# Gathers of a routed expert layer: spread thinly over the blocks, then released by the shared expert's progress

## The chip, the core and the metric

The kernel runs on one core of a Trainium2 chip. The metric is the device time of one execution in microseconds; lower is better. A core has five engines that run their own instruction streams and meet at semaphores: TensorE (PE; its weight loads are listed as PEld), VectorE (DVE), ScalarE (ACT), GpSimd (POOL) and SyncE (SP, which here only issues transfers). An indirect DMA, whose row addresses come from a table in memory, is issued by GpSimd.

## The reference, cut to what matters

Input x is 32 sequences of 128 tokens with 128 features. A gated cross-attention layer is added to it; then a mixture of experts:

```python
x = x + tanh(g_xattn) * cross_attention(layernorm(x), ctx)      # 16 heads of 8
n = layernorm(x)
shared = gelu(n @ sW1 + sb1) @ sW2 + sb2                        # 128 -> 512 -> 128, every token
w = softmax(n @ gW + gb)                                        # 15 experts
top3, which = top_k(w, 3)
routed = sum_k top3[k] * (gelu(n @ rW1[which_k] + rb1) @ rW2[which_k] + rb2)   # 128 -> 256 -> 128
x = x + tanh(g_ffn) * (shared + routed + n)
```

All is float32; the gelu is the exact one.

## The kernel before, in words

The 32 sequences are tiles of 128 tokens, and four tiles make a group; there are NG = 8 groups (GB = 4 tiles each) and two halves of four groups (HALF = 4). K = 3 experts are chosen for each token, so a group has GB * K = 12 pairs of tile and choice.

The program has three stages.

1. Attention, tile by tile. Beside it the router works out for each token and choice a row in a DRAM buffer ordered by expert, and GpSimd scatters the normalised tokens there, 128 rows per indirect DMA (L551).
2. Blocks. NU = 76 blocks of 256 rows, NB = 38 for each half, all of one expert each. For block u: SP loads the rows (L412) and the expert's pack of weights (L423, four buffers); TensorE turns them (L1451), ScalarE copies them out (L787, `xs_hi_ready`), VectorE makes the remainder (L1029) and stages the first layer's weights (L1041); TensorE runs layer 1 (L1461 to L1463), ScalarE the gelu (L795), TensorE layer 2 (L1471), VectorE adds the bias (L1049, `y_ready`) and SP stores the result to DRAM (L499, `rows_out`).
3. Shared expert and return. For each group j = 0 to 7, TensorE turns the normalised tokens (L1563), runs layer 1 in four chunks (L1574 to L1576, `s_l1`, one count per chunk) and layer 2 (L1586, `s_l2`, one count per group). Layer 1 of group j+1 is issued ahead of layer 2 of group j. ScalarE copies (L827) and does four gelus per group (L840, `s_gelu`). VectorE makes the remainder (L1235) and adds the shared result to the tokens in two steps (L1242, L1246).

What stands around the change is the way back of the routed rows. GpSimd gathers them with indirect DMAs (`gather(n)`, L618): number n is group j = n // 12 and one of its twelve tile-and-choice pairs, 128 rows of 512 bytes each, 96 gathers in all. Each group has a buffer of its own (`back[j]`). Gather 0 waits for the addresses and for all stores of the first half's blocks (L611 to L613); gather 48, the first of the second half, does the same for the second half, that is, for the store of the last block. GpSimd works through its list strictly in order. In the block stage the gathers are released by `xs_hi_ready`: one in each block from u = NB + 4 = 42 to 75, two in those with u % 3 == 0. After the last block the rest follow with no wait between them but that of gather 48.

VectorE adds a group's gathered rows, times their gates, to the tokens: `combine(i, k)` (L1178, three times four steps) waits for all twelve gathers of group i and for the shared result of i. The combines stand in VectorE's list behind `add_shared(j)`, group i behind j in a tuple of tuples (L1254): groups 0 to 5 behind j = 0 to 5, group 6 behind j = 7. The last group is done tile by tile (`combine_last`, L1167). SP stores a group when it is combined (L517), the last group tile by tile (L520).

Of the kernel before, what the change touches and what calls it, by code (L numbers as in the profile page):

```python
# [17 lines left out]
def flamingo_kernel(nc, x, ctxT, g_xattn, g_ffn, wqT, wkT, wvT, woT, w1_chunks, b1_cols, sW2, packs, b2, sb2,  # L18
# [11 lines left out]
    GB = 4  # L30
    NG = B // GB
# [5 lines left out]
    CR, CS = 2, 4  # L37
    K = 3
# [5 lines left out]
    NB = BT * K // BLK + E - 1  # L44
    NU = 2 * NB
# [16 lines left out]
    with ExitStack() as ctx:  # L62
# [3 lines left out]
        def sem(name):  # L66
            return ctx.enter_context(nc.semaphore(name))
# [219 lines left out]
        xs_hi_ready = sem("xs_hi_ready")  # L287
# [8 lines left out]
        s_l1 = sem("s_l1")  # L296
        s_gelu = sem("s_gelu")
        s_l2 = sem("s_l2")
# [225 lines left out]
        def _(pool):  # L524
# [79 lines left out]
            def gather(n):  # L604
                j, m = divmod(n, GB * K)
                half = j // HALF
                if n == 0:
                    pool.wait_ge(st_done, B * HG)
                    pool.wait_ge(av_done, B)
                if n % (HALF * GB * K) == 0:  # L610
                    pool.wait_ge(back_step, half * 8 + 8)  # L611
                    for q in range(NY):
                        pool.wait_ge(rows_out[q], 16 * len(range(q, NB * (half + 1), NY)))  # L613
                if j < NG - 1:
                    k, b = divmod(m, GB)
                else:
                    b, k = divmod(m, K)
                nc.gpsimd.indirect_dma_start(back[j][:, k * GB + b, :], None, yd[half][:, :],  # L618
                                             bass.IndirectOffsetOnAxis(ap=back_row[:, j, b * K + k:b * K + k + 1], axis=0)).then_inc(back_in[j] if j < NG - 1 else last_in[b], 16)

            def pow_logits(r, first, end):
                pool.wait_ge(route_step, r * ROUTE + 4)
                ins = nc.gpsimd.tensor_tensor(expd[:, first:end], euler[:].unsqueeze(2).broadcast_to([P, end - first, E + K]), shifted[:, first:end], ALU.pow)  # L623
                if end == GB:
                    ins.then_inc(soft_exp, 1)

            later = [(NG - 3, m) for m in range(1, GB * K)] + [(r, m) for r in (NG - 2, NG - 1) for m in range(GB * K)]
            for u, (r, m) in enumerate(later):
# [8 lines left out]
                    pow_logits(NG - 1, 0, GB // 2)  # L637
                if u == 13:
                    pow_logits(NG - 1, GB // 2, GB)
            given = 0  # L640
            for u in range(NB + 4, NU):
                pool.wait_ge(xs_hi_ready, u + 1)
                for n in range(given, given + (2 if u % 3 == 0 else 1)):
                    gather(n)
                given = n + 1
            for n in range(given, NG * GB * K):
                gather(n)

        @block.scalar
# [200 lines left out]
        def _(dve):  # L850
# [319 lines left out]
            def combine(j, k):  # L1170
                dve.wait_ge(back_in[j], GB * K * 16)
                if k == 0:
                    dve.wait_ge(s_added, j + 1)
                else:
                    dve.wait_ge(combined, j * K + k)
                for b in range(GB):
                    t = j * GB + b
                    ins = nc.vector.scalar_tensor_tensor(x_all[:, t, :], back[j][:, k * GB + b, :], gate_of[:, t, k:k + 1], x_all[:, t, :],  # L1178
                                                         ALU.mult, ALU.add)
                ins.then_inc(combined, 1)  # L1180
# [52 lines left out]
            def trail_shared(j):  # L1233
                dve.wait_ge(s_hi_ready, j + 1)
                nc.vector.tensor_tensor(s_lo[j % 2], psum[:, j % 2, :], s_hi[j % 2].bitcast(F32), ALU.subtract).then_inc(s_lo_ready, 1)  # L1235

            def add_shared(j):
                dve.wait_ge(s_l2, j + 1)
                if j >= 1:
                    dve.wait_ge(s_added, j)  # L1240
                group = slice(j * GB, (j + 1) * GB)
                nc.vector.tensor_tensor(mixed, psum[:, 4 + j % 2 * 2, :].rearrange("p (b d) -> p b d", b=GB), xn2_all[:, group, :], ALU.add).then_inc(s_mixed, 1)  # L1242
                dve.wait_ge(s_mixed, j + 1)
                if j == 0:
                    dve.wait_ge(base_added, NG)
                nc.vector.scalar_tensor_tensor(x_all[:, group, :], mixed, tanh_g[:, 1:2], x_all[:, group, :], ALU.mult, ALU.add).then_inc(s_added, 1)  # L1246
# [3 lines left out]
            for j in range(NG):  # L1250
                if j + 2 < NG:
                    trail_shared(j + 2)
                add_shared(j)
                for i in ((0,), (1,), (2,), (3,), (4,), (5,), (), (6,))[j]:  # L1254
                    for k in range(K):
                        combine(i, k)
            for b in range(GB):
# [403 lines left out]
```

## Time and profile before

| | |
|---|---|
| median of 3 runs | 440.97 us (438.98 to 441.24) |
| the profiled execution | 441.24 us |
| its span, first to last instruction | 439.4 us |
| PE, DVE, ACT, POOL busy | 87%, 71%, 62%, 60% of the span |
| mean granted TensorE clock | 0.967 of full speed |
| gathers L618 | 96, 0.94 us median |

The span is what the rows' times refer to: 0 is its start. "Idle before" in a row is the time its engine stood still ahead of it, and the arrow names what it waited for last. "Issue" is time in which the engine waited for nothing that the profile shows. For GpSimd, a gather's busy time is the making of its transfer; the rows arrive later.

### The profile page before, as it was taken

Reading aid. Unit: us, or ns where it says so; the run is one execution under the profiler, and the core shown is the slowest. Engines: PE = TensorE matmul, PEld = TensorE weight load, DVE = VectorE, ACT = ScalarE, POOL = GpSimd, SP = SyncE. Lnnn points to the kernel's source line nnn. Section 1 sums busy time; section 2 is a strip of 40 time slices with the busy share of each in tenths; the row PEclk is TensorE's granted clock in tenths of the full one; section 3 lists DMA queues with packets and bytes.
Section 4 is the critical chain, followed back from the end, with each engine's and each line's share of the span. In section 5 each row is a group of like instructions: output and inputs, shape, how many; then the busy total and the mean of one; then the engine's idle time right before and its main releaser. Section 6 shows DMA issues by size and latency. Waiting matters only on the chain.

```text
span 439.4 us, 12038 instructions
## 1 busy us (share of the span) xinstructions
PE 381.7 (87%) x3870; PEld 338.4 (77%) x3870; DVE 310.7 (71%) x1016; ACT 273.5 (62%) x609; POOL 262.0 (60%) x248
## 2 busy tenths in 40 slices
PE   3289999898989899989999897799899989999940
PEld 2267878687877788878899896688898988989940
DVE  5655777888788878786769775577676663477862
ACT  4248888897888787778656454455565656453500
POOL 8900220376768667665978876106576655777772
PEclk9859999999999999999999899999999999999995
DMA  4549775455555435454677688668888883233332
GB/s 139 138 116 237 233 207 143 143 146 182 138 146 151 139 120 171 139 159 157 194 230 217 189 240 257 207 203 227 255 244 238 247 237 103 53 101 97 78 78 68
DMA packets 67975, 74.35 MB, mean 169 GB/s; under 512 B 10468, under 2 KB 59236, under 8 KB 67912
## 3 DMA queue, kind: packets, MB, share of 16 engines
q1 hardware_dynamic: 59304, 56.84, 44.4%
q0 software_dynamic: 6800, 14.46, 11.7%
q10 hardware_dynamic: 1808, 2.28, 1.6%
q8 instruction: 32, 0.52, 0.5%
q14 instruction: 31, 0.25, 0.2%
HBM read 43.68 MB, written 29.29 MB: 166 GB/s over the span
## 4 chain that ended last, share of the span: by engine, by line
PE 43%; POOL 14%; DMA 10%; DVE 9%; issue 9%; SPq 8%; ACT 4%; ACTq 1%; DVEq 0%; POOLq 0%
POOL k_heads L618 8%; PE psum L1337 7%; PE psum L1471 7%; PE psum L1354 5%; PE psum L1317 3%; DMA xn<-in_packs 3%; POOL expd L623 3%; PE psum L1461 3%; POOL q_stack L618 2%; SPq L412 2%; PE psum L1463 2%; PE psum L1462 2%; SPq L423 2%; PE psum L1365 2%; PE psum L1451 2%
## 5 line engine op out<-in xcount | busy, mean ns | idle before, releaser
L551 POOL DMA_INDIRECT rows_by_expert<-xn_all,row_of x96 | 95.1, 990 | 45.3 <-issue 16.0
L618 POOL DMA_INDIRECT k_heads<-outs_by_block,back_row x60 | 57.7, 961 | 26.2 <-issue 14.9
L703 ACT ACTIVATE probs<-psum 77x512 f32<-77x512 f32 x128 | 68.8, 588 | 6.4 <-PE psum L1337 4.9
L893 DVE TENSOR_REDUCE max_cols<-psum 128x4 fp32r<-128x312 f32 x128 | 55.4, 474 | 8.5 <-PE psum L1317 8.5
L1461 PE MATMUL psum<-q_parts,w_ring 128*128 128x256 f32 x152 | 49.2, 324 | 11.6 <-ACT probs L795 9.1
L1337 PE MATMUL psum<-q_stack,k_heads 128*77 128x128 f32 x512 | 54.2, 244 | 1.0 <-ACT q_stack L695 0.7
L1337 PEld LDWEIGHTS psum<-q_stack,k_heads 128*77 128x77 f32 x512 | 44.0, 151 | 13.1 <-issue 5.3
L1041 DVE CAST w_ring<-w 128x512 fp32r x76 | 35.8, 471 | 23.6 <-issue 17.9
L787 ACT ACTIVATE q_parts<-psum 128x256 fp32r<-128x256 f32 x76 | 29.1, 384 | 30.0 <-PE psum L1451 27.0
L1317 PE MATMUL psum<-k_heads,q_stack 128*128 128x312 f32 x128 | 36.5, 361 | 11.2 <-DMA q_stack<-q_parts 7.9
L1029 DVE TENSOR_TENSOR q_parts<-psum,q_parts 128x256 fp32r<-128x256 f32 x76 | 31.9, 421 | 17.2 <-ACT q_parts L787 15.3
L1462 PE MATMUL psum<-q_parts,w_ring 128*128 128x256 f32 x152 | 42.7, 281 | 0.0
L1463 PE MATMUL psum<-q_parts,w_ring 128*128 128x256 f32 x152 | 42.7, 281 | 0.0
L1461 PEld LDWEIGHTS psum<-q_parts,w_ring 128*128 128x128 f32 x152 | 28.9, 190 | 16.4 <-issue 12.7
L618 POOL DMA_INDIRECT v_pad<-outs_by_block,back_row x24 | 23.4, 974 | 29.9 <-DMA outs_by_block<-probs 18.8
L1049 DVE TENSOR_TENSOR probs<-psum,probs 128x256 f32<-128x256 f32 x76 | 32.0, 421 | 7.5 <-PE psum L1471 5.0
L1354 PE MATMUL psum<-probs,v_pad 128*32 128x128 f32 x1024 | 34.6, 276 | 0.9 <-DVE rank L989 0.9
L1354 PEld LDWEIGHTS psum<-probs,v_pad 128*32 128x32 f32 x1024 | 26.0, 109 | 7.4 <-issue 4.9
L1317 PEld LDWEIGHTS psum<-k_heads,q_stack 128*128 128x128 f32 x128 | 20.6, 198 | 13.6 <-issue 8.7
L1451 PE MATMUL psum<-ident_sb,w_raw 128*128 128x128 f32 x152 | 29.7, 279 | 1.2 <-DMA w_raw<-rows_by_expert 1.1
L1586 PEld LDWEIGHTS psum<-w_shared,probs 128*128 128x128 f32 x256 | 29.7, 192 | 0.6
L1586 PE MATMUL psum<-w_shared,probs 128*128 128x128 f32 x256 | 29.7, 275 | 0.0
(170 smaller groups left out, 956.2 us busy)
## 6 DMA issues: line engine op xcount, KB each, us to landing
w_raw<-rows_by_expert SPq DMA_DIRECT2D x76, 128.0 KB
outs_by_block<-probs SPq DMA_DIRECT2D x76, 128.0 KB
q_stack<-q_split SPq DMA_DIRECT2D x21, 256.0 KB
k_heads<-k_split SPq DMA_DIRECT2D x90, 39.0 KB
rows_by_expert<-zeros SPq DMA_DIRECT2D x24, 128.0 KB, 4.3
q_split<-q_parts SPq DMA_DIRECT2D x6, 512.0 KB
k_split<-k_parts SPq DMA_DIRECT2D x8, 312.0 KB, 2.7
xn<-in_packs SPq DMA_DIRECT2D x19, 129.0 KB
```

Source lines behind the costliest of these rows:

```text
L551: nc.gpsimd.indirect_dma_start(xd[:, :], bass.IndirectOffsetOnAxis(ap=row_of[:, r, m:m + 1], axis=0), xn2_all[:, r * GB + m // K, :], None ...
L618: nc.gpsimd.indirect_dma_start(back[j][:, k * GB + b, :], None, yd[half][:, :], bass.IndirectOffsetOnAxis(ap=back_row[:, j, b * K + k:b * ...
L703: nc.scalar.activation(probs[0:KV, n % 2, hg * 512:(hg + 1) * 512], st_ps[hg % 2][0:KV, :], ACT.Exp, scale=SCALE).then_inc(exp_done, 1)
L893: nc.vector.tensor_reduce(max_cols[:, n % 2, hg * HQ:(hg + 1) * HQ], s_ps[hg % 2][:, 0:HQ * KP].rearrange("q (h k) -> q h k", h=HQ), AX.X, ...
L1317: nc.tensor.matmul(s_ps[hg % 2][:, 0:HQ * KP].rearrange("q (h k) -> q h k", h=HQ), q_stack[:, g % 2, hg, b * S:(b + 1) * S], k_heads[:, g ...
L1337: ins = nc.tensor.matmul(st_ps[hg % 2][0:KV, hh * S:(hh + 1) * S], k_heads[:, g % 2, hg, hh, b, 0:KV], q_stack[:, g % 2, hg, b * S:(b + 1) ...
L1354: ins = nc.tensor.matmul(a_ps[c * 32:(c + 1) * 32, half * S:(half + 1) * S], v_pad[:, g % 2, at:at + 32], probs[:, n % 2, h * S:(h + 1) * ...
L1451: ins = nc.tensor.transpose(psum[:, u % 2, c * P:(c + 1) * P], x_rows[u % NX][:, c, :], ident_sb[:])
L1461: nc.tensor.matmul(ps, w1_now[u % NX][:, 0, c, :], xs_hi[u % 2], start=True, stop=False)
L1462: nc.tensor.matmul(ps, w1_now[u % NX][:, 0, c, :], xs_lo[u % 2], start=False, stop=False)
L1463: nc.tensor.matmul(ps, w1_now[u % NX][:, 1, c, :], xs_hi[u % 2], start=False, stop=True).then_inc(l1_done, 1)
L1586: ins = nc.tensor.matmul(psum[:, 4 + j % 2 * 2, b * P:(b + 1) * P], hid_s[j % 2][:, c, b * P:(b + 1) * P], w2_shared[:, c, :], start=c == ...
```

## The change

Two places change. In GpSimd's list, each block from u = 42 to 75 releases exactly one gather (34 in all), and of the remaining 62 the first 40 get a wait of their own: five per shared group j, on the first and third chunk of layer 1, the second and fourth gelu and the end of layer 2 of group j. In VectorE's list, the combines of groups 2 to 6 stand behind later shared groups.

```diff
-            given = 0
-            for u in range(NB + 4, NU):
-                pool.wait_ge(xs_hi_ready, u + 1)
-                for n in range(given, given + (2 if u % 3 == 0 else 1)):
-                    gather(n)
-                given = n + 1
-            for n in range(given, NG * GB * K):
+            in_blocks = NU - NB - 4
+            for n in range(in_blocks):
+                pool.wait_ge(xs_hi_ready, NB + 4 + n + 1)
+                gather(n)
+            for n in range(in_blocks, NG * GB * K):
+                j, part = divmod(n - in_blocks, 5)
+                if j < NG:
+                    pool.wait_ge((s_l1, s_l1, s_gelu, s_gelu, s_l2)[part], (j * CS + 1, j * CS + 3, j * CS + 2, j * CS + 4, j + 1)[part])
                 gather(n)
...
-                for i in ((0,), (1,), (2,), (3,), (4,), (5,), (), (6,))[j]:
+                for i in ((0,), (1,), (), (2,), (3,), (), (4,), (5, 6))[j]:
                     for k in range(K):
                         combine(i, k)
```

## Rows read from the trace of the kernel before

**Rows 1.** The chain that ended last, from the page: by engine, by line.

```profile
PE 43%; POOL 14%; DMA 10%; DVE 9%; issue 9%; SPq 8%; ACT 4%; ACTq 1%; DVEq 0%; POOLq 0%
POOL k_heads L618 8%; PE psum L1337 7%; PE psum L1471 7%; PE psum L1354 5%; PE psum L1317 3%; DMA xn<-in_packs 3%; POOL expd L623 3%; PE psum L1461 3%; POOL q_stack L618 2%; SPq L412 2%; PE psum L1463 2%; PE psum L1462 2%; SPq L423 2%; PE psum L1365 2%; PE psum L1451 2%
```

**Rows 2.** GpSimd's timeline, gathers: start, us, what, idle before.

```profile
299.02 0.96 POOL L618 DMA_INDIRECT v_pad<-outs_by_block,back_row  x1 [0.30 <-issue]
300.28 0.94 POOL L618 DMA_INDIRECT v_pad<-outs_by_block,back_row  x1 [0.30 <-ACT q_parts L787]
301.53 0.94 POOL L618 DMA_INDIRECT v_pad<-outs_by_block,back_row  x1 [0.30 <-issue]
...
367.08 0.94 POOL L618 DMA_INDIRECT k_heads<-outs_by_block,back_row  x1 [0.31 <-issue]
370.51 0.94 POOL L618 DMA_INDIRECT k_heads<-outs_by_block,back_row  x1 [2.49 <-DMA outs_by_block<-probs]
...
392.97 1.45 POOL L618 DMA_INDIRECT k_heads<-outs_by_block,back_row  x1 [0.30 <-issue]
...
430.35 0.94 POOL L618 DMA_INDIRECT q_stack<-outs_by_block,back_row  x1 [0.30 <-issue]
```

**Rows 3.** The chain that ended last, in order of time, its end: start, us, what.

```profile
430.35 3.38 DMA q_stack<-outs_by_block,back_row
433.75 0.36 DVE x_all L1167
...
434.52 0.35 DVE x_all L1167
```

**Rows 4.** VectorE's timeline: the step that waits for each shared layer 2.

```profile
378.51 0.69 DVE L1242 TENSOR_TENSOR v_pad<-psum,xn_all 128x512 f32<-128x512 f32 x1 [4.90 <-PE psum L1586]
...
385.32 0.69 DVE L1242 TENSOR_TENSOR v_pad<-psum,xn_all 128x512 f32<-128x512 f32 x1 [0.62 <-PE psum L1586]
...
412.54 0.69 DVE L1242 TENSOR_TENSOR v_pad<-psum,xn_all 128x512 f32<-128x512 f32 x1 [1.00 <-PE psum L1586]
...
418.92 0.69 DVE L1242 TENSOR_TENSOR v_pad<-psum,xn_all 128x512 f32<-128x512 f32 x1 [1.17 <-PE psum L1586]
...
422.49 0.69 DVE L1242 TENSOR_TENSOR v_pad<-psum,xn_all 128x512 f32<-128x512 f32 x1 [2.09 <-PE psum L1586]
```

**Rows 5.** Windows: length, busy (count) of PE, PEld, DVE, ACT, POOL; clock, DMA, GB/s.

```profile
370.00:422.00 52.00, 52.00 (x370) 47.80 (x369) 34.37 (x92) 24.75 (x38) 39.30 (x41) 1.00 0.31 81
```

**Rows 6.** ScalarE's timeline, the first shared gelus.

```profile
369.67 2.73 ACT L840 ACTIVATE probs<-psum,b1c 128x512 f32<-128x512 f32 x4 [1.35 <-PE psum L1576]
```

**Rows 7.** Timeline of all engines: two engines wait for one L787.

```profile
336.69 0.38 ACT L787 ACTIVATE q_parts<-psum 128x256 fp32r<-128x256 f32 x1
337.10 0.42 DVE L1029 TENSOR_TENSOR q_parts<-psum,q_parts 128x256 fp32r<-128x256 f32 x1 [1.14 <-ACT q_parts L787]
337.34 0.94 POOL L618 DMA_INDIRECT k_heads<-outs_by_block,back_row  x1 [1.08 <-ACT q_parts L787]
```

**Rows 8.** VectorE's timeline, one combine of twelve steps.

```profile
414.13 3.63 DVE L1178 SCALAR_TENSOR_TENSOR x_all<-k_heads,gate_of,x_all 128x128 f32<-128x128 f32 x12
```

**Rows 9.** Block stage: a window; then waits of PE, ACT (total, times, longest).

```profile
297.00:367.00 70.00, 65.43 (x561) 63.65 (x561) 46.50 (x109) 40.80 (x103) 45.22 (x47) 1.00 0.82 236
...
PE psum L1461 <- ACT probs L795: 4.2, 4, 1.6
...
ACT probs L795 <- DMA xn<-in_packs: 5.0, 3, 2.4
```

**Rows 10.** The page: GpSimd's DMA queue (packets, MB, share); the scatters' group.

```profile
q0 software_dynamic: 6800, 14.46, 11.7%
...
L551 POOL DMA_INDIRECT rows_by_expert<-xn_all,row_of x96 | 95.1, 990 | 45.3 <-issue 16.0
```

**Rows 11.** Windows of L787 alone: length, busy (one per block), clock, DMA, GB/s.

```profile
235.00:297.00 62.00, 9.98 (x26) 0.97 0.71 216
299.70:363.00 63.30, 12.24 (x32) 1.00 0.84 243
```

## The prediction

> **What bounds the kernel now.** I read the kernel from its end backwards. The chain of waits on the page [rows 1] puts 8% and 3% of the span on GpSimd's gathers (L618), so the question is where those shares lie. GpSimd's timeline answers it [rows 2]: the last gather starts at 430.35, and 48 gathers run from 370.51 with nothing between them but the 0.30 us that every one has in front of it, whoever was late. That is one start per (430.35 - 370.51) / 47 = 1.273 us; the undisturbed ones stand 1.25 us apart (0.94 busy and 0.30), and a few are busy for longer, up to 1.45. What is left behind the last gather is short and serial [rows 3]: 3.38 us until its rows have landed, three VectorE steps that end at 434.87, the last store. From the last gather's start to the end of the span it is 439.4 - 430.35 = 9.05 us. TensorE is done before that: its last shared layer ends at about 422.5, where VectorE's last L1242 begins [rows 4]. It is also full up to then, 52.00 busy of 52 us at a granted clock of 1.00 [rows 5]. So the tail has two bounds side by side, TensorE until 422.5 and GpSimd until 431, and **the second decides the end**. Gather 48 cannot start sooner than about 370: it is the first of the second half, and it waits 2.49 us for the last block's store [rows 2].
>
> **What the change does to the count.** Before, the block stage releases one gather per block for 34 blocks (u = 42 to 75) and a second one in each of the 12 blocks with u % 3 == 0: 46, and two more (46 and 47) follow before the store. The timeline shows just these 48 before 370.51. After, 34 are released in the blocks, so 62 are left for the tail instead of 48 behind the store. Removed from the block stage: 12 gathers, or 14 counted up to the store. Added to GpSimd: a wait before each of the gathers 34 to 73.
>
> **The added waits, one by one.** For shared group j the five gathers wait for the first and third matmul group of layer 1, the second and fourth gelu, and the end of layer 2. Gather 34 + 5j + 4 waits for s_l2 >= j + 1. TensorE issues layer 1 of group j+1 ahead of layer 2 of group j, so when layer 2 of j is done, the first four waits of group j+1 are met, or nearly: these four run back to back and the fifth stands until the next layer 2. VectorE's L1242 waits for the same semaphore and shows when it comes [rows 4]: 378.51, 385.32, then every 6.8 us to 412.54, then 418.92 and 422.49 (eight rows, of which five stand). Five gathers take 5 x 1.25 = 6.25 us, or 6.36 at the mean of 1.273, against 6.8: so the waits bind, and GpSimd stands still for some 0.5 us per group. Gather 34 can start at about 369.9 (the gelu that waits for the same first group starts at 369.67 [rows 6]), 38 at 378.7, 43 at 385.5, and so on; 63 at 412.8; 68 waits for the seventh layer 2. GpSimd's own reaction to a semaphore is longer than VectorE's: on one and the same L787 (ends 337.07) VectorE starts at 337.10 and GpSimd at 337.34 [rows 7], 0.24 us later. So gather 68 starts at 418.92 + 0.24 = 419.16. The five before it end just in time (412.78 + 5 x 1.273 = 419.15). The waits of 69 to 72 are met by then, 73's (422.49) by its turn at 425.5. In the block stage, gathers with a wait already met stand 1.25 apart too (299.02, 300.28, 301.53 in [rows 2]), so a met wait costs nothing.
>
> **The sum.** 68 to 95 are 28 gathers, 27 starts: 27 x 1.273 = 34.4 us (33.7 at 1.25). The last starts at 419.16 + 34.4 = 453.5 instead of 430.35: **+23.2 us**. What is queued behind a waiting gather is only the next gather; who waits for these is VectorE in the combines.
>
> **The moved combines.** Group 2 goes from j = 2 to 3, 3 to 4, 4 to 6, and 5 and 6 stand behind the last shared group. A combine of twelve steps takes 3.63 us [rows 8] and each needs its twelve gathers landed. Gather 35 (group 2) is in at some 374, needed at 400; 47 starts at 385.5 + 4 x 1.25 = 390.5, needed at 407; 59 starts at 407.2, needed at 420. None makes VectorE wait ahead of TensorE, which has never waited for VectorE in this stretch [rows 5]. Group 5 (gather 71) lands at about 426, group 6 (gather 83) starts at 438.3, lands near 441 and is combined by 445; the last group's sets of three are done one by one as their gathers land. So VectorE is idle again when gather 95 lands, and the 9.05 us behind the last gather stay. I price the combines and the SP stores that wait for them at 0; if VectorE's work did stand behind the last gather, a whole 3.63 would be added.
>
> **What the block stage gets back.** Everything above hangs on when the blocks end, and 12 gathers fewer may let them end sooner. From 297 to 367 TensorE is busy 65.43 of 70 us with the DMA engines at 0.82 [rows 9]; it waits 4.2 us for L795, and L795 in turn for the weight packs' transfers: for one of the four buffers alone, ScalarE waits 5.0 us [rows 9]. Upper bound: all of TensorE's gap goes, 70 - 65.43 = 4.6 us. In between, from the queue's row [rows 10]: 192 indirect transfers of 64 KB are 12.58 of q0's 14.46 MB, and 11.7% of 439.4 us is 51.4, so one of them occupies the 16 engines for 51.4 x 0.87 / 192 = 0.23 us, and 12 for 2.8 us. Lower bound: with gathers in the stretch the blocks aren't slower than without, 32 L787 in 63.3 us (1.98 each) against 26 in 62 us (2.38 each) in the stretch before it [rows 11], so the gain can be 0. Nearest is that last row, and I take 1.0.
>
> The Trainium skill says (DMA: Bandwidth & Descriptors, SWDGE vs HWDGE vs iDMA) that software-made and hardware-made descriptors feed different queues inside each DMA engine, which serves them in turn. By that rule a gather takes turns from the very pack transfers that ScalarE waits for, and the full 2.8 us would come back: 461.6 instead of 463.4. The pace of the blocks in the trace doesn't bear it out, as said, so I stay near the row.
>
> **Total.** +23.2 - 1.0 = +22.2. The profiled execution took 441.24 us (span 439.4 and 1.84 around it), so 441.24 + 22.2 = 463.4. The median of the runs is 440.97, 0.27 below: **463.2**.
>
> **Rivals.**
> (a) The waits don't bind, GpSimd runs from gather 34 to 95 without a stop: 369.9 + 61 x 1.273 = 447.6 for the last start, +17.2, less 1.0 for the blocks: 457.2 by the median. For it: only the margin per group of 0.4 us is small. Against it: 38 can't pass 378.5, and each later stop stands on a row of [rows 4]. Chance 0.05.
> (b) The block stage gets the whole of its gap back: +23.2 - 4.6 = +18.6, 459.6. For it: the packs' waits. Against it: the pace above, and a shortage of packs comes from their own 129 KB each. Chance 0.08.
> (c) Not slower: relief of the DMA engines in the blocks pays for all. It decides from 23 us on, and TensorE, which does the same work at a clock of 1.00 either way, has 4.6 us of gap there. That it reaches further would need a cost of the gathers in the rows and shared layers that the trace doesn't show; it would come out at 441 or less. Chance 0.03.
> (d) A semaphore wait costs GpSimd its 0.24 us each time, met or not, or late combines hold the end: five waits are 1.2, one combine 3.6: 464.4 to 466.8. Chance 0.09.
> My forecast has the remaining 0.75. Its own spread is small: 0.7 us for the gathers' pace, 1 to 2 for the blocks, and runs of this kernel lie 2.3 us apart. The range goes from 459.5, where (b) is, to 466.0, inside (d). About 0.5% (2.2 us) is what can be told from no change. Slower 0.96; of the rest, faster 0.02 and within 0.02.
>
> **What would show it.** In the profile after: 34 gathers before the last block's store, and gather 48 (the fifth of j = 2) near 392, not 370; a stop of about 4 us before gather 38, then one before every fifth gather, 0.4 to 0.9 us each, until 419; then 28 without one, and the last at 452 to 454, 30 us behind TensorE's end; VectorE waiting for gathers at the end; TensorE's end moved by the blocks' gain and nothing else (421 to 422.5). I would be wrong if TensorE ended more than 3 us sooner, if the gathers stood under 1.25 us apart in the tail, or if the last gather started before 449.

## The result, and the profile after

| | before | after |
|---|---|---|
| median (range) | 440.17 us (438.98 to 441.24, 4 runs) | 464.42 us (464.15 to 465.46, 4 runs) |
| profiled execution's span | 439.4 us | 463.6 us |
| last gather starts | 430.35 | 454.47 |
| TensorE's last layer 2 ends, about | 422.5 | 423.9 |
| mean granted clock | 0.967 | 0.936 |

The ratio is 1.0559, 95% interval 1.0526 to 1.0590: 5.6% slower. 463.2 had been forecast. Some executions of any kernel here fall in a slower state, over 1.5% above its fastest; ratios leave them out, medians and ranges do not. Most of the fall in the mean granted clock is the longer tail, in which TensorE has nothing to do: the clock is 0.50 from 440 to 463 us.

GpSimd's timeline of the changed kernel (start, us, what, idle before) answers to [rows 2]:

```profile
364.58 0.95 POOL L618 DMA_INDIRECT k_heads<-outs_by_block,back_row  x1 [1.11 <-ACT q_parts L788]
371.27 0.95 POOL L618 DMA_INDIRECT k_heads<-outs_by_block,back_row  x1 [5.74 <-PE psum L1577]
372.67 0.95 POOL L618 DMA_INDIRECT k_heads<-outs_by_block,back_row  x1 [0.45 <-PE psum L1577]
...
375.17 0.95 POOL L618 DMA_INDIRECT k_heads<-outs_by_block,back_row  x1 [0.30 <-ACT probs L841]
380.17 0.94 POOL L618 DMA_INDIRECT k_heads<-outs_by_block,back_row  x1 [4.05 <-PE psum L1587]
...
386.98 0.94 POOL L618 DMA_INDIRECT k_heads<-outs_by_block,back_row  x1 [0.86 <-PE psum L1587]
...
420.57 0.95 POOL L618 DMA_INDIRECT k_heads<-outs_by_block,back_row  x1 [0.42 <-PE psum L1587]
421.82 1.07 POOL L618 DMA_INDIRECT k_heads<-outs_by_block,back_row  x1 [0.30 <-issue]
...
454.47 0.94 POOL L618 DMA_INDIRECT q_stack<-outs_by_block,back_row  x1 [0.30 <-issue]
```

One reads the tail's structure from the last column. Gather 33 is the last of the block stage (364.58). GpSimd then stands still for 5.74 us until the first shared matmul group is done, and for 4.05 until the first layer 2; after that it stands still once in five gathers, 0.86 us at 386.98 and 0.42 at 420.57. Between those stops, from gather 38 on, a gather with a wait of its own that is already met has the same 0.30 in front of it as one without. From 420.57 on nothing stops it: 27 starts in 33.90 us, 1.256 each.

VectorE's timeline of the changed kernel, the steps that answer to [rows 4] and [rows 8]:

```profile
420.34 0.69 DVE L1243 TENSOR_TENSOR v_pad<-psum,xn_all 128x512 f32<-128x512 f32 x1 [4.89 <-PE psum L1587]
...
427.04 3.62 DVE L1179 SCALAR_TENSOR_TENSOR x_all<-k_heads,gate_of,x_all 128x128 f32<-128x128 f32 x12 [0.30 <-DMA k_heads<-outs_by_block,back_row]
442.00 3.62 DVE L1179 SCALAR_TENSOR_TENSOR x_all<-k_heads,gate_of,x_all 128x128 f32<-128x128 f32 x12 [11.33 <-DMA k_heads<-outs_by_block,back_row]
...
457.19 1.12 DVE L1168 SCALAR_TENSOR_TENSOR x_all<-q_stack,gate_of,x_all 128x128 f32<-128x128 f32 x3 [2.84 <-DMA q_stack<-outs_by_block,back_row]
```

VectorE is no longer paced by TensorE at the end: it stands still for 11.33 us until group 6 has landed.

Windows of the changed kernel (columns as in [rows 5]), the block stage and the shared stage:

```profile
297.00:367.00 70.00, 66.73 (x557) 64.89 (x556) 48.23 (x108) 42.36 (x106) 32.72 (x34) 0.98 0.77 222
367.00:422.00 55.00, 54.03 (x380) 49.41 (x379) 29.61 (x74) 26.20 (x40) 33.53 (x36) 1.00 0.25 68
```

Against [rows 9], 34 gathers stand in the block stage instead of 47, and the DMA engines' share falls from 0.82 to 0.77. TensorE's idle time falls from 4.6 to 3.3 us, and yet the shared stage does not begin sooner.

**A step that no view of the chain shows.** The chain's last steps [rows 3] end with VectorE at 434.87 before and 458.32 after, and the span ends 4.6 and 5.2 us later. The last store has landed 1.6 us behind VectorE's end, both times; what fills the rest is the program's closing line, L62. Of the kernel before (count, ns, first and last start):

```profile
L62 POOLq DRAIN  x1: 23092/23092/23092, 416.1 to 416.1; - x1
...
L62 SPq DRAIN  x1: 7/7/7, 436.6 to 436.6; - x1
L62 SPq EVENT_SEMAPHORE  x1: 17/17/17, 439.4 to 439.4; - x1
```

and of the changed kernel:

```profile
L62 POOLq EVENT_SEMAPHORE  x2: 17/17/17, 463.4 to 463.5; - x2
L62 POOLq DRAIN  x1: 22900/22900/22900, 440.4 to 440.4; - x1
...
L62 SPq DRAIN  x1: 7/7/7, 460.1 to 460.1; - x1
```

GpSimd's DRAIN is taken up by its queue while gathers are still running, and it ends at 416.1 + 23.09 = 439.2 before and 440.4 + 22.90 = 463.3 after: 8.9 us behind the start of the last gather, both times. SyncE, whose last store has landed, is ready at 436.6 before and at 460.1 after, and waits. So some 2.6 us of the span's end before, and 3.3 after, belong to GpSimd and to nothing in the chain of landing, combine and store.

### The profile page after: what moved, and what is told of

It is laid out like the page before. It is cut to its first block, busy times and chain, and to the rows that moved or that the text cites. A ratio compares the mean times of both kernels' runs of the same rounds, so it can differ in the third digit from the quotient of the medians.

```text
span 463.6 us, 12039 instructions
## 1 busy us (share of the span) xinstructions
PE 383.8 (83%) x3870; PEld 339.9 (73%) x3870; DVE 311.7 (67%) x1016; ACT 274.1 (59%) x609; POOL 261.6 (56%) x248
## 4 chain that ended last, share of the span: by engine, by line
PE 55%; DVE 9%; POOL 9%; DMA 8%; issue 7%; SPq 6%; ACT 4%; ACTq 1%; DVEq 0%; POOLq 0%
PE psum L1472 8%; PE psum L1338 7%; PE psum L1587 5%; PE psum L1355 5%; POOL k_heads L618 3%; PE psum L1318 3%; PE psum L1462 3%; POOL expd L623 3%; PE psum L1464 2%; PE psum L1463 2%; POOL q_stack L618 2%; PE psum L1452 2%; SPq L412 2%; DMA q_stack<-q_split 2%; PE psum L1575 2%
## 5 line engine op out<-in xcount | busy, mean ns | idle before, releaser
L1042 DVE CAST w_ring<-w 128x512 fp32r x76 | 39.1, 515 | 23.2 <-issue 16.4
```

The lines of the kernel that those rows point to most:

```text
L1042: nc.vector.tensor_copy(w1_now[u % NX], w1[:, :, bass.ds(e * CR + CS, CR), :]).then_inc(staged, 1)
```

## The experiments

"Behind the turns" below is the time from TensorE's first shared turn (L1563, or L1561 and the like where lines moved) to the start of the last gather. It takes out where each execution's block stage happened to end. One row per profiled execution, from the traces' starts; "u = 42 to turns" goes from the start of the 43rd L787, the block that releases the first gather, to the weight load of the first turn, which starts 0.11 us ahead of the turn itself.

```
                                first turn   last gather   behind   last gather   u = 42
                                                           turns    to span end   to turns
before                            366.6        430.35       63.8       9.09         70.4
after                             368.0        454.47       86.5       9.09         70.2
GpSimd's list only                367.7        456.08       88.4       9.09         71.0
combines only                     366.5        430.88       64.4       9.09         70.6
thin, no waits                    366.8        442.20       75.4       9.09         67.6
all released, with waits          366.2        437.71       71.5       9.09         68.6
none in the blocks                364.0        480.96      117.0       9.09         68.3
last tile by choice               369.2        432.68       63.5       9.10         71.3
last group left out               366.4        414.95       48.6      18.64         69.9
```

**1. GpSimd's list only.**

```diff
-                for i in ((0,), (1,), (), (2,), (3,), (), (4,), (5, 6))[j]:
+                for i in ((0,), (1,), (2,), (3,), (4,), (5,), (), (6,))[j]:
```

> Only GpSimd's list is changed (thin release and the waits); the combines stand where they did before. My theory: the added time is GpSimd's, so nearly all of it stays, and the moved combines are what keeps VectorE out of the way. The combine of group 4 stands behind shared group 4 here and needs gather 59, which in the changed kernel starts at 408.64 and lands near 411.3, while VectorE reaches it at 408.6: it waits about 2.8 us, the remainder step of group 7 comes late, TensorE slips by about 2 us, and gather 68, which waits for TensorE's seventh layer 2, with it. So 464.4 + 2 = 466.5 us. Rival, the moved combines carry part of the added time (VectorE late at the end): then this is faster than the changed kernel, 461 to 463.

Measured: 465.82 us (463.26 to 466.97), ratio to before 1.0485 (1.0401 to 1.0570); the kernel before ran at a median of 443.03 beside it. VectorE and then GpSimd in its trace:

```profile
410.90 3.62 DVE L1179 SCALAR_TENSOR_TENSOR x_all<-k_heads,gate_of,x_all 128x128 f32<-128x128 f32 x12 [2.55 <-DMA k_heads<-outs_by_block,back_row]
...
428.40 3.62 DVE L1179 SCALAR_TENSOR_TENSOR x_all<-k_heads,gate_of,x_all 128x128 f32<-128x128 f32 x12 [11.89 <-DMA k_heads<-outs_by_block,back_row]
...
422.08 0.94 POOL L618 DMA_INDIRECT k_heads<-outs_by_block,back_row  x1 [2.23 <-PE psum L1587]
```

The forecast mechanism is there: VectorE waits 2.55 us for group 4, and gather 68 starts at 422.08, after a stop of 2.23 us instead of 0.42. Its last gather is 1.9 us later behind the turns than in the changed kernel (88.4 against 86.5). The device times alone would not tell the two apart. The whole loss is thus in GpSimd's list; the moved combines cost nothing, and in this pair of profiles they save some 2 us.

**2. The combines only.**

```diff
-                for i in ((0,), (1,), (2,), (3,), (4,), (5,), (), (6,))[j]:
+                for i in ((0,), (1,), (), (2,), (3,), (), (4,), (5, 6))[j]:
```

> Only the combines are moved; GpSimd's list is that of before. My theory: VectorE gets a queue at the end. From the trace of before: shared group 6 added by 420.4, combine of group 4 to 424.0, shared group 7 added by 425.5, combines of 5 and 6 (3.6 us each) to 432.7, the last group's tiles (1.13 each) to 437.3 instead of 434.87: +2.4, 442.6 us. Rival, the combines hide in VectorE's idle time whatever their place: no change, 440.2.

Measured: 441.72 us, ratio 0.9968 (0.9936 to 0.9999). Not slower: my theory's +2.4 us missed and the rival's time held. Its reason did not, for VectorE did get its queue:

```profile
425.09 7.16 DVE L1178 SCALAR_TENSOR_TENSOR x_all<-k_heads,gate_of,x_all 128x128 f32<-128x128 f32 x24
432.16 4.23 DVE L1167 SCALAR_TENSOR_TENSOR x_all<-q_stack,gate_of,x_all 128x128 f32<-128x128 f32 x12
```

It works from 425.09 to 436.39 without a stop and ends 5.51 us behind the start of the last gather, where before it ended 4.52 behind. The span still ends 9.09 behind that gather. This miss sent me to the closing line: VectorE's end does not set the span's end.

**3. The thin release without the tail's waits.**

```diff
             for n in range(in_blocks, NG * GB * K):
-                j, part = divmod(n - in_blocks, 5)
-                if j < NG:
-                    pool.wait_ge((s_l1, s_l1, s_gelu, s_gelu, s_l2)[part], ...
                 gather(n)
```

> The changed kernel without the tail's forty waits; 34 gathers in the blocks, 62 behind. My theory: GpSimd is the tail's bound, so its last gather starts at the start of gather 34 (about 365.8, right behind gather 33 at 364.58) + 61 x 1.2555 = 442.4, which is 12 us sooner than in the changed kernel (454.47): 464.4 - 12.0 = 452.4 us. So the waits cost 12 and the thinning 12. Rival, the waits only order what is bound by TensorE anyway (or the engine that gathers is not the end's bound): 462 to 464.

Measured: 453.20 us (451.03 to 455.87), ratio 1.0224 (1.0131 to 1.0318). GpSimd's timeline:

```profile
363.39 0.94 POOL L618 DMA_INDIRECT k_heads<-outs_by_block,back_row  x1 [0.87 <-ACT q_parts L785]
364.64 0.94 POOL L618 DMA_INDIRECT k_heads<-outs_by_block,back_row  x1 [0.30 <-issue]
...
442.20 0.94 POOL L618 DMA_INDIRECT q_stack<-outs_by_block,back_row  x1 [0.30 <-issue]
```

It never stands still from 363.39 on. The last gather had been expected at 442.4 and stands at 442.20. Behind the turns, the thinning costs 75.4 - 63.8 = 11.6 us (11.0 against experiment 2, which has the same order of combines) and the waits, on top of it, 86.5 - 75.4 = 11.1. They share the loss about equally. The thinning costs less than the gathers that it moves: gather 34 starts at 364.64, where gather 48 before had to wait for the last block's store until 370.51, so some 6 us of the 14 gathers more run ahead of that store.

**4. All released in the blocks, with the waits.** In the kernel before, with the changed order of combines:

```diff
             for n in range(given, NG * GB * K):
+                j, part = divmod(n - given, 5)
+                if j < NG:
+                    pool.wait_ge((s_l1, s_l1, s_gelu, s_gelu, s_l2)[part], ...
                 gather(n)
```

> The release of before in the blocks (46 gathers), then the waits of the changed kernel, five gathers per shared group from gather 46 on, and its order of combines. My theory: what decides is how many gathers are left when TensorE's seventh layer 2 is done. Here that is gather 80 at 419.2, 15 starts behind it: 419.2 + 15 x 1.2555 = 438.0, against 430.35 before: +7.6, 447.8 us. Rival, the thinning in the blocks is the whole cost and the waits nothing: 440 to 441.

Measured: 449.98 us (448.61 to 450.27), ratio 1.0150 (1.0075 to 1.0224).

```profile
418.78 0.94 POOL L618 DMA_INDIRECT k_heads<-outs_by_block,back_row  x1 [0.31 <-PE psum L1589]
...
437.71 0.94 POOL L618 DMA_INDIRECT q_stack<-outs_by_block,back_row  x1 [0.30 <-issue]
```

The last gather stands at 437.71 (438.0 expected). The waits cost 71.5 - 63.8 = 7.7 us (7.1 against experiment 2) also where nothing is thinned, so the rival is out. The two costs are not a sum (11.6 and 7.7 against 22.7 together): thinning delays the work, and the waits stop GpSimd from using the time it would catch up in.

**5. None in the blocks.**

```diff
-            for u in range(NB + 4, NU):
-                pool.wait_ge(xs_hi_ready, u + 1)
-                for n in range(given, given + (2 if u % 3 == 0 else 1)):
-                    gather(n)
-                given = n + 1
+            pool.wait_ge(xs_hi_ready, NU)
```

> No gather in the block stage at all: all 96 follow the last block's release, without waits, with the changed kernel's order of combines. It asks what gathers cost the blocks. Theory: nothing; the last block's layer 2 ends where it does in the others (the turns of the shared groups begin at 366 to 368 in the five profiles so far), GpSimd runs from about 366 and its last gather starts at 366 + 95 x 1.25 = 484.9, the span ends 9.1 behind it: 494, 496 us in all. Rival, the 46 gathers take turns from the blocks' transfers: the blocks end 3 to 5 us sooner, at 362 to 364, and all behind it too, 491 to 493.

Measured: 492.35 us (2 runs), ratio 1.1172 (1.1108 to 1.1237). GpSimd's first gather, and the block stage's window for TensorE (length, busy, clock, DMA, GB/s):

```profile
360.73 0.99 POOL L618 DMA_INDIRECT v_pad<-outs_by_block,back_row  x1 [81.08 <-DMA outs_by_block<-probs]
...
300.00:363.00 63.00, 60.52 (x517) 1.00 0.68 201
```

Two parts of my sum were off: the gathers begin at 360.73, not at 366 (the last `xs_hi_ready` comes that much ahead of the block's end), and the 95 starts take 1.266 us each instead of 1.25, 1.5 us in all. So the time falls in the rival's range, but not for the rival's reason: GpSimd's row sets it, and it does not wait for the blocks' end. The turns do begin at 364.0, sooner than in any other profile. The last column of the table says how much of that is the gathers. From u = 42 the stage takes 68.3 us without a gather, 70.2, 71.0 and 67.6 with 34, and 70.4, 70.6, 68.6, 71.3 and 69.9 with 46 or more. The means are 68.3, 69.6 and 70.2. The order is the rival's, its size is not: 1.9 us for 46 gathers, where one kind's executions lie 2.7 to 3.4 apart. With one profile of this kernel, whether it is anything at all stays open; that 12 gathers give back 2.8 us would not fit a difference of that size.

**6. The last tile by choice.**

```diff
+        final_in = [sem(f"final{k}_in") for k in range(K)]
...
-                                             ... .then_inc(back_in[j] if j < NG - 1 else last_in[b], 16)
+                                             ... .then_inc(back_in[j] if j < NG - 1 else last_in[b] if b < GB - 1 else final_in[k], 16)
...
                 for k in range(K):
+                    if b == GB - 1:
+                        dve.wait_ge(final_in[k], 16)
```

> The kernel before, with a semaphore of its own for each of the last tile's three gathers, so that two of the three last VectorE steps (0.38 us each) run before the last rows land. Theory A, the span ends when GpSimd is done with its program, 9.09 us behind the start of its last gather (that distance is 9.09 in all six profiles so far, while the last VectorE step ends 3.5 to 5.5 us ahead of the end): no change, 1.000. Rival B, the serial chain of the prediction (landing, steps, store) ends the span: 0.75 us faster, 0.998.

Measured: 442.06 us, ratio 1.0024 (0.9993 to 1.0054): no change. In its trace VectorE ends 3.18 us behind the start of the last gather instead of 4.52, and the span 9.10 behind it.

**7. VectorE late.**

```diff
                 dve.wait_ge(s_added, NG)
+                if b == GB - 1:
+                    for _ in range(14):
+                        nc.vector.tensor_tensor(w, w, w, ALU.add).then_inc(late, 1)   # w: 360 columns of `where`
+                        ...
```

> The kernel before, with fourteen idle VectorE additions (360 columns, some 0.48 us each, 6.7 in all) between the landing of the last tile's rows and its three steps. Theory A (GpSimd's own end): SyncE is ready at 436.65 and GpSimd at 439.25 before, so 2.6 us of the delay are absorbed; VectorE ends at 441.6, SyncE at 443.4, the span at 443.6: +4.1. Rival B (the serial chain ends the span): +6.7.

Measured: 447.71 us (444.61 to 451.56), ratio 1.0136 (1.0082 to 1.0190). Its profiled execution took 451.56 us, the longest of the four; only distances inside it are used.

```profile
435.25 0.94 POOL L619 DMA_INDIRECT q_stack<-outs_by_block,back_row  x1 [0.30 <-issue]
438.70 7.90 DVE L1169 TENSOR_TENSOR where<-where 128x360 f32<-128x360 f32 x14 [3.12 <-DMA q_stack<-outs_by_block,back_row]
446.63 1.13 DVE L1176 SCALAR_TENSOR_TENSOR x_all<-q_stack,gate_of,x_all 128x128 f32<-128x128 f32 x3
...
L62 POOLq DRAIN  x1: 23393/23393/23393, 420.7 to 420.7; - x1
...
L62 SPq DRAIN  x1: 7/7/7, 449.5 to 449.5; - x1
```

The additions took 7.90 us, not 6.7. GpSimd's DRAIN ends at 444.1, 8.9 behind the last gather as ever, but VectorE ends at 447.76, SyncE is ready at 449.5 and the span ends at 449.8, 14.5 behind the gather: 5.4 us more than 9.09, for 7.9 us of delay. The missing 2.5 are the time by which GpSimd was later than SyncE. The ratio's interval, +3.6 to +8.4 us, holds both theories, so here it is the trace that decides, not the time.

**8. The last group left out.**

```diff
-            for n in range(given, NG * GB * K):
+            for n in range(given, (NG - 1) * GB * K):
...
-                dve.wait_ge(last_in[b], K * 16)
```

> The twelve gathers of the last group are left out and its combines read what is in the buffer; the rest is the kernel before. Theory A: GpSimd's last gather starts at about 415.1, so it is done at 424 and no longer sets the end. VectorE ends its last tile at 427.5 + 4.5 = 432, SyncE is ready 1.8 later and the span ends at 434, 5.4 us sooner than before, of twelve gathers that cost 15. The distance from the last gather to the end is then 19, and GpSimd's closing step follows SyncE's within 0.2 us. Rival B (a closing time of about 2.6 us always stands behind SyncE): 436.5.

The kernel leaves out the last group's routed rows, so its output is wrong; only its time is of use. Measured: 435.92 us (434.10 to 437.20), ratio 0.9892 (0.9840 to 0.9943); the span is 433.6. The last gather starts at 414.95, and the closing line reads:

```profile
L62 POOLq EVENT_SEMAPHORE  x2: 17/17/17, 433.4 to 433.5; - x2
L62 POOLq DRAIN  x1: 22338/22338/22338, 400.5 to 400.5; - x1
...
L62 SPq DRAIN  x1: 7/7/7, 433.4 to 433.4; - x1
```

GpSimd is done at 400.5 + 22.3 = 422.8 and waits; SyncE comes at 433.4, and now nothing lies between it and the end. Rival B wanted 2.6 us there. Twelve gathers less are 15.4 us on GpSimd but 5.8 on the span, since VectorE, fed by TensorE until 422.3, is the next bound.

## Why the prediction was right, and where it was not

- **The bound** (GpSimd's row of gathers, not TensorE). Held. Experiments 3, 4 and 5 move the time with the gathers left behind, to 0.3 us of the starts expected in 3 and 4, while TensorE's work is the same; experiment 8 takes gathers away until VectorE is the bound. Behind the turns, the changed list costs 86.5 - 63.8 = 22.7 us, where I had 23.2.
- **The count and the stops.** 62 gathers in the tail, waits that bind at every fifth, the last stop at gather 68: held. The stops were 4.05 and then 0.86 to 0.42 us, as forecast; I had not named the 5.74 ahead of gather 34.
- **GpSimd's reaction,** 0.24 us behind VectorE [rows 7]: 420.57 against 420.34, 0.23. A met wait costs nothing: held.
- **Pace.** 27 starts took 33.90 us, not 34.4. The 1.273 was not the chance of one execution: the last 27 starts average 1.273 to 1.284 in the five kernels that keep the first kernel's release (before, experiments 2, 6, 7 and 8), and 1.248 to 1.261 in the other five. The long gathers make the difference, and most lie where VectorE is in the middle of certain steps. Of the kernel before, beside the gather at 392.97 [rows 2]:

```profile
392.85 0.75 DVE L1246 SCALAR_TENSOR_TENSOR x_all<-v_pad,tanh_g,x_all 128x512 f32<-128x512 f32 x1
```

  That gather starts 0.12 us behind this step's start and ends, 1.45 us long, 0.82 us behind its end. In the ten traces 59 gathers start while a cast (L1041), an L1246 or a combine step has been running for over 0.07 us and has over 0.20 to go: 57 of them take over 1.0 us, and end 0.81 to 0.87 us behind that step. Steps that read PSUM do not go with it: of 109 gathers that start in the middle of one (L1029, L1049, L1235, L1242) none takes over 1.0 us. In the changed kernel's tail VectorE is busy for only 15.5 of the 41 us from 422 to 463. No run varied this on purpose, so it is what the traces show together and not a tested cause.
- **The blocks' gain.** I took 1.0 us off. In the profiled pair the shared stage began 1.4 us later instead. All of that lag was there before any gather: the first L787 of the blocks starts at 202.30 against 200.66, the 43rd at 297.75 against 296.05. Shortly ahead of the first stands a stretch at the lower of the clock's two levels (0.50, 1.2 GHz), which the kernel before has not; the changed kernel, then the kernel before (length, TensorE busy, clock, DMA, GB/s):

```profile
196.30:199.60 3.30, 3.30 (x42) 0.50 0.65 163
196.30:199.60 3.30, 3.14 (x50) 1.00 0.71 207
```

  The size fits, but that this stretch makes the lag is not shown. From the 43rd L787 to the turns the changed kernel is 0.3 us shorter: TensorE's idle time there falls from 4.6 to 2.7 us, but its busy time grows by 1.6, part of it in a second such stretch, which lowers the mean to 0.95 in this window, where the same window before had 1.00:

```profile
297.00:330.00 33.00, 32.44 (x271) 0.95 0.78 224
```

  Over all profiles thinning goes with 0.6 us less between u = 42 and the turns, within the scatter. So the term of 1.0 is not shown to exist. The measured +24.2 of span is more than the +22.2 of the sum by this 1.4 and by the 1.0, less the 0.5 of the pace. By the same lag TensorE's end (423.9) and the last gather (454.47) stand outside the 421 to 422.5 and the 452 to 454 that I had named. The row for the lower bound [rows 11] was also misread: the stretch from 235 to 297 is not one without such transfers, for GpSimd issues scatters of the same 64 KB there:

```profile
L551 POOL DMA_INDIRECT rows_by_expert<-xn_all,row_of x22 | 22.8, 1035 | 9.9 <-issue 5.1 <-ACT q_parts L787 4.8
```

- **"The 9.05 us behind the last gather stay".** The number held in every kernel in which GpSimd ended last (9.09 seven times, 9.10 once), the reason given for it did not. I read it as a serial chain of landing, three steps and a store. That chain was done 2.6 us sooner before and 3.3 after; the DRAIN of GpSimd's queue sets the end. That the 9.05 came out all the same is luck: both hang on the same gather, and GpSimd's close came later than the chain in both kernels. Where they part, the step fails: experiment 2 was forecast by it at +2.4 and measured at none, and rival (d)'s "one combine, 3.6" would have been 0.3 to 1.0, what is left of 3.6 behind the 3.3 or 2.6 us.
- **The combines at 0.** Held for the end. Under the waits their old order costs about 2 us more (experiment 1).
- **Rival (a)** had the wrong size: without the waits GpSimd does not begin at 369.9 but right behind gather 33, near 364.6, so the kernel without waits takes 453.2, not 457.2. The waits were therefore worth 11 us and not 6.
- **The rule on queues served in turn** (the Trainium skill, DMA: Bandwidth & Descriptors, SWDGE vs HWDGE vs iDMA) and the 2.8 us worked out beside it: the traces don't bear out that size. With 46 gathers taken out of the stage it was 1.9 us shorter, inside the scatter.

## What to carry to other kernels

When an engine that issues transfers at a fixed pace ends last, an issue that is held back for good order is paid at the end, less only what runs while the engine would have stood still anyway, and a wait on another engine's progress sets its pace to that engine's, even where the queue is behind; before pacing a queue, count what is left behind the last release and multiply by its pace. Order consumers by when their data land, which cost nothing here, rather than holding back the producer. And read the closing instructions of every engine, not only the chain: a distance from an engine's last work to the end of the span that stays the same to 0.01 us, while the consumers' end behind that work moves between 3.2 and 5.5 us, points at that engine's own close. A run that delays the consumers, and one that takes that work away, tell.

## What the runs showed of the hardware

- GpSimd's DRAIN at the program's end closes 8.9 us behind the start of the last indirect DMA in nine traces, 5.4 to 6.3 us after its rows have landed (2.5 to 3.4 us); in experiment 8 it ended 7.9 us behind it. Its record starts 14 us ahead of the last gather, since the queue takes it up early. What it waits for, the records don't say, and no run here tests it.
- An indirect gather of 128 rows of 512 bytes has a pace of 1.25 us on GpSimd (0.94 and 0.30), the same with or without a met wait, beside blocks at a DMA share of 0.85 and in the tail at 0.3. It takes up to 1.45 us where it starts in the middle of a cast, an L1246 or a combine step of VectorE: 57 of 59 such took over 1.0 us. In the middle of a VectorE step that reads PSUM none of 109 did.
